# Angles in their own group, maxima by transposes, values first in the last period, and the last layer norm in the experts' block

### What is the reference?

```python
x = normal(8, 3, 512, 192)                       # 8 sequences of 512 tokens
# 1. embedding: sines and cosines of 2*pi*x*freq (6 bands), times W (192 columns)
h = einsum('bnf,of->bno', concat([sin(xb), cos(xb)]).reshape(b, n, -1), W)
# 2. attention, 12 heads of 16, and a layer norm
h = layernorm(h + softmax(q @ k.T / 4) @ v @ w_proj.T + b_proj)
# 3. 8 experts, top 2, capacity 1280 slots each; y = buf + w2 @ (silu(g) * u)
y_tok = y.reshape(E * cap, D)[didx]
out = (cw[:, None] * y_tok).reshape(N, TOP_K, Dx).sum(axis=1)
h = layernorm(h + out)
```

### What was edited?

There are four parts. VectorE forms an angle in the group in which ScalarE rounds it, from the third group on; the first two groups form one each and pass the rest on. The last quarter of a sequence's normalisation moves behind the angles of the second group, and in the last period behind the first pass. The maxima are turned by transposes in place of matmuls with the identity. In the last period ScalarE copies the values before it issues its 24 transfers. The combine becomes the end of the experts' block: its loads, sums and norms follow on each engine's own stream, its result is written in place, and three sequences' rows lie in a region that the first block used.

```diff
--- before.py
+++ after.py
@@ -99,6 +99,7 @@
 H_AT = 0
 QK_STEPS = {2: 0, 3: 1, 5: 2}
 LATE_ROWS_AT = 1
+EARLY_F = 3
 EMBED_AT = NPV - B_SLOTS
 
 
@@ -179,13 +180,13 @@
         flat = early[:, :, :].rearrange("p c s -> p (c s)")
         w13_first = flat[:, 0:3 * 2 * HID].rearrange("p (k n) -> p k n", k=3)
         w2_first = flat[:, 6 * HID:6 * HID + HID // P * D].rearrange("p (c n) -> p c n", n=D)
-        firsts = (nws, w13_first, w2_first)
+        later = flat[:, 7 * HID + HID // 2:7 * HID + HID // 2 + EARLY_F * TILES * TOPK * D]
+        firsts = (nws, w13_first, w2_first, later)
         tok_attention(nc, x, fband, wtok, wqkv, wproj, gate, nw, w13, w2, consts, buf, ybuf, h1d, cst, early,
                       firsts, gap_all, kept_all)
         h1_all = sb("h1_all", [P, BATCHES * TILES, D])
         cw = sb("cw", [P, BATCHES * TILES, TOPK])
-        experts(nc, w13, w2, buf, ybuf, h1d, cst, firsts, h1_all, cw, gap_all, kept_all)
-        combine(nc, ybuf, out, cst, h1_all, cw)
+        experts(nc, w13, w2, buf, ybuf, h1d, out, cst, firsts, h1_all, cw, gap_all, kept_all)
 
 
 def tok_attention(nc, x, fband, wtok, wqkv, wproj, gate, nw, w13, w2, consts, buf, ybuf, h1d, cst, early,
...
@@ -607,7 +608,7 @@
 
                 if not is_first(i) and not is_last(i):
                     residual, normed, turned, scaled, picked, placed = tail(i - 1, i)
-                later, coming_steps = [], []
+                later, behind = [], []
                 for g, two, some in twos(i):
                     coming, later = later, []
                     for kind, u in two:
@@ -622,21 +623,18 @@
                             (residual, turned, picked, placed)[u]()
                             if u < 2:
                                 later.append((normed, scaled)[u])
-                    if g == 1 and not is_first(i):
-                        normalise(i - 1, QUADS - 1)
                     for part in coming:
                         part()
-                    made = steps_made(g, some)
-                    for e in coming_steps + (made[0:1] if g == 0 else []):
+                    steps = behind + steps_made(g, some)
+                    now, behind = (steps[:1], steps[1:]) if g < 2 else (steps, [])
+                    for e in now:
                         which, step = step_of(bt, nxt, e + 1)
                         if which is not None:
                             angle(which, step)
-                    coming_steps = made[1:] if g == 0 else made
-
-                for e in coming_steps:
-                    which, step = step_of(bt, nxt, e + 1)
-                    if which is not None:
-                        angle(which, step)
+                    if g == 1 and not is_first(i) and not is_last(i):
+                        normalise(i - 1, QUADS - 1)
+                if is_last(i):
+                    normalise(i - 1, QUADS - 1)
                 if bt is not None:
                     transposed(bt)
                     rest(bt, 0)
@@ -762,14 +760,6 @@
                 nc.scalar.activation(high[:, g, :], raw[:, g % 2, :], ACT.Copy).then_inc(high_in, 1)
 
             def attention(i, bt, nxt):
-                if is_last(i):
-                    act.wait_ge(low_in, 3 * i + 3)
-                    for g in range(1, QUADS):
-                        for to, w, s, jh, n, src in pieces:
-                            if jh:
-                                first, at = w * 64 + jh * 32 + s * HD, 64 * s + HD * n
-                                act.dma_start(to[at:at + HD, 2 * g + jh, :].bitcast(F32),
-                                              src[first:first + HD, g, :].bitcast(F32)).then_inc(qk_spread[g], 16)
                 for g, two, some in twos(i):
                     if ("v", 0) in two:
                         for kind, x in two:
@@ -778,6 +768,14 @@
                             nc.scalar.activation(v[:, 2 * x:2 * x + 2, :, 0:HD],
                                                  p[:, :, 0:D].rearrange("p t (h d) -> p t h d", d=HD), ACT.Copy
                                                  ).then_inc(left[place(i, u)[0]], 1)
+                        if is_last(i):
+                            act.wait_ge(low_in, 3 * i + 3)
+                            for g in range(1, QUADS):
+                                for to, w, s, jh, n, src in pieces:
+                                    if jh:
+                                        first, at = w * 64 + jh * 32 + s * HD, 64 * s + HD * n
+                                        act.dma_start(to[at:at + HD, 2 * g + jh, :].bitcast(F32),
+                                                      src[first:first + HD, g, :].bitcast(F32)).then_inc(qk_spread[g], 16)
                     for e in steps_made(g, some):
                         make(bt, nxt, e)
                     if ("t", 1) in two:
@@ -931,7 +929,7 @@
             def maxima_rows(x, done):
 
                 for t in range(TILES):
-                    last = nc.tensor.matmul(side[0:32, 1, t * P:(t + 1) * P], mx[x][:, t, :], ident, start=True, stop=True)
+                    last = nc.tensor.transpose(side[0:32, 1, t * P:(t + 1) * P], mx[x][:, t, :], ident)
                 last.then_inc(done, 1)
 
             def values(i, x):
...
@@ -1137,6 +1135,23 @@
         sg_in, av_in, ah_in, al_in = sem("sg_in"), sem("av_in"), sem("ah_in"), sem("al_in")
         y_full, rest_in, y_in = sem("y_full"), sem("rest_in"), sem("y_in")
         y_out = [sem(f"y_out{s}") for s in range(2)]
+        f_low = sb("f_low", [P, BATCHES - EARLY_F, TILES, TOPK, D])
+        f_early = later.rearrange("p (b t k d) -> p b t k d", t=TILES, k=TOPK, d=D)
+        r = h1_all[:, :, :].rearrange("p (b t) d -> p b t d", t=TILES)
...
+        def f_of(b):
+
+            return f_early[:, b] if b < EARLY_F else f_low[:, b - EARLY_F]
+
         ident = cst[:, C_ID:C_ID + P]
         block = ctx.enter_context(nc.Block())
 
@@ -1180,6 +1195,16 @@
             with sp.Fori(1, E // 2 - 1) as ep:
                 pair(ep, True)
             pair(E // 2 - 1, False)
+
+            for s in range(2):
+                sp.wait_ge(y_out[s], 32 * NG * E // 2)
+            for b in range(BATCHES):
+                sp.dma_start(f_of(b).rearrange("p t k d -> p t (k d)"),
+                             ybuf.rearrange("(b t p k) d -> b p t (k d)", t=TILES, p=P, k=TOPK)[b]).then_inc(got[b], 16)
+            for b in range(BATCHES):
+                sp.wait_ge(res_in, b + 1)
+                sp.dma_start(out[b].rearrange("(t p) d -> p t d", p=P), r[:, b, :, :]).then_inc(written, 16)
+            sp.wait_ge(written, BATCHES * 16)
 
         @block.tensor
         def _(pe):
@@ -1313,6 +1338,24 @@
                 pair(ep, True)
             pair(E // 2 - 1, False)
             leave(E // 2 - 1, PG - 1)
+
+            def square(b):
+
+                act.wait_ge(less_in, b + 1)
+                for m in range(TILES):
+                    last = nc.scalar.activation(f_of(b)[:, m, 0, :], r[:, b, m, :], ACT.Square, bias=less[:, b, m:m + 1],
+                                                accum_out=squares[:, b, m:m + 1])
+                last.then_inc(squares_in, 1)
+
+            square(0)
+            for b in range(BATCHES):
+                if b + 1 < BATCHES:
+                    square(b + 1)
+                act.wait_ge(shift_in, b + 1)
+                for m in range(TILES):
+                    last = nc.scalar.activation(r[:, b, m, :], r[:, b, m, :], ACT.Identity,
+                                                scale=rstd[:, b, m:m + 1], bias=shift[:, b, m:m + 1])
+                last.then_inc(res_in, 1)
 
         @block.vector
         def _(dve):
@@ -1408,6 +1451,21 @@
             pair(E // 2 - 1, False)
             leave(E // 2 - 1, PG - 1)
 
+            dve.wait_ge(kept_h1, 1)
+            for b in range(BATCHES):
+                dve.wait_ge(got[b], 16)
+                for k in range(TOPK):
+                    for m in range(TILES):
+                        if k:
+
+                            dve.wait_ge(sum_step, b * TOPK * TILES + m + 1)
+                        nc.vector.scalar_tensor_tensor(
+                            out=r[:, b, m, :], in0=f_of(b)[:, m, k, :], scalar=cw[:, b * TILES + m, k:k + 1],
+                            in1=r[:, b, m, :], op0=ALU.mult, op1=ALU.add,
+                            accum_out=sums[:, b, m:m + 1] if k else None).then_inc(sum_step, 1)
+                dve.wait_ge(sum_step, (b + 1) * TOPK * TILES)
+                nc.vector.tensor_scalar(less[:, b, :], sums[:, b, :], -1.0 / D, None, ALU.mult).then_inc(less_in, 1)
+
         @block.gpsimd
         def _(pool):
             def write(ep, m):
@@ -1426,60 +1484,12 @@
             pool.wait_ge(h1_got, 16)
             pool.wait_ge(weight_step, 6)
             for t in range(NT):
-                nc.gpsimd.tensor_scalar(h1_all[:, t, :], h1_all[:, t, :], keepw[:, t:t + 1], 1.0, ALU.mult, ALU.mult)
```

(61 more changed lines are left out.)

### What did one profiled run look like?

How to read it: one execution, slowest core, us unless ns; L and a number is a source line. 1 busy time by engine, 2 the same in 40 slices (tenths; PEclk the granted TensorE clock), 3 DMA queues, 4 the chain that set the end, 5 groups by cost and what they waited for, 6 DMA issues and landing times. The chain is left out here.

```text
span 1521.7 us, 23794 instructions
## 1 busy us (share of the span) xinstructions
PE 1330.8 (87%) x8416; PEld 1100.2 (72%) x8416; DVE 919.5 (60%) x1606; ACT 816.9 (54%) x1270; POOL 217.9 (14%) x244
## 2 busy tenths in 40 slices
PE   7989899989989998998999899947736998999960
PEld 7988758848875884886588488613236998999960
DVE  7337637746863874685387468347625675666635
ACT  6535565465456547545754754431505665666637
POOL 0000000200120030012003001200220253222223
PEclk9989999999989999998999999975757999999985
DMA  8630011012011110201111010020106333332107
GB/s 341 267 61 16 22 32 46 30 33 51 27 42 36 50 39 17 60 12 42 42 45 42 19 45 11 24 60 23 62 32 234 107 94 109 115 103 58 51 28 246
DMA packets 66803, 105.55 MB, mean 69 GB/s; under 512 B 24689, under 2 KB 45279, under 8 KB 65202
## 3 DMA queue, kind: packets, MB, share of 16 engines
q1 hardware_dynamic: 58770, 91.06, 19.3%
q0 software_dynamic: 6912, 12.63, 2.4%
q10 hardware_dynamic: 1056, 1.00, 0.3%
HBM read 52.46 MB, written 34.68 MB: 57 GB/s over the span
## 5 line engine op out<-in xcount | busy, mean ns | idle before, releaser
L866 PE MATMUL tokacc<-wk,early 128*128 128x192 f32 x3456 | 599.1, 331 | 11.9 <-ACT early L728 10.4
L866 PEld LDWEIGHTS tokacc<-wk,early 128*128 128x128 f32 x3456 | 561.6, 191 | 49.2 <-issue 35.7
L619 DVE TENSOR_REDUCE mx<-pair 128x2 f32<-128x1024 f32 x192 | 225.9, 1217 | 92.3 <-PE pair L954 89.7
L801 ACT ACTIVATE pr<-pair 128x1024 f32<-128x1024 f32 x192 | 185.2, 1041 | 84.7 <-PE pair L995 84.5
L728 ACT ACTIVATE early<-early 128x1024 f32<-128x1024 f32 x112 | 114.5, 1022 | 188.5 <-DVE early L457 188.1
L440 DVE SCALAR_TENSOR_TENSOR early<-early,fb 128x1024 f32<-128x1024 f32 x96 | 122.6, 1277 | 110.9 <-ACT early L717 109.5
L1208 PE MATMUL psG<-zz,w13h 128*128 128x256 f32 x960 | 170.7, 286 | 0.0
L717 ACT ACTIVATE early<-early,fb 128x1024 int32<-128x1024 f32 x96 | 109.7, 1144 | 97.6 <-PE tokacc L866 92.6
L1208 PEld LDWEIGHTS psG<-zz,w13h 128*128 128x128 f32 x960 | 138.2, 192 | 0.0
L1208 PE MATMUL psG<-zz,w13l 128*128 128x256 f32 x640 | 128.9, 283 | 0.0
L954 PE MATMUL pair<-kx,qx 48*128 48x512 f32 x384 | 88.0, 501 | 37.3 <-DVE mx L619 23.7
(11 more groups left out here) (138 smaller groups left out, 1588.9 us busy)
## 6 DMA issues: line engine op xcount, KB each, us to landing
early<-in_x SPq DMA_DIRECT2D x16, 512.0 KB, 3.8
slot_rows<-pr SPq DMA_DIRECT2D x4, 1930.0 KB, 16.0
zin<-slot_rows SPq DMA_DIRECT2D x40, 193.0 KB, 2.4
pick_out<-osb SPq DMA_DIRECT2D x8, 768.0 KB, 19.1
early<-in_w SPq DMA_DIRECT2D x4, 1536.0 KB, 6.6
w13r<-in_w SPq DMA_DIRECT2D x4, 1536.0 KB, 6.9
f<-pick_out SPq DMA_DIRECT2D x8, 768.0 KB, 9.9
wk<-in_wtok SPq DMA_DIRECT2D x9, 576.0 KB, 9.8
```

Of the source, the lines that this page charges most:

```text
L619: nc.vector.tensor_reduce(mx[x][:, t, k:k + n + 1:n], p[:, :, :], AX.X, ALU.max, negate=True).then_inc(left[place(i, unit(i, ("a", u)))[0] ...
L801: nc.scalar.activation(pr[:, n % 2, 2 * j:2 * j + 2, :], p[:, :, :], ACT.Exp, scale=HD ** -0.5).then_inc(left[place(i, u)[0]], 1)
L866: last = nc.tensor.matmul(tokacc[:, t, 0:D], feat[:, slot % RING_F, m * SEQ + t * P:m * SEQ + (t + 1) * P], wk[:, kt, :], start=(slot == 0 ...
```

### How fast was the old version?

| | |
|---|---|
| median of 3 runs | 1523.39 us (1522.93 to 1527.37) |
| profiled execution, its time and its span | 1523.59 us, 1521.7 us |
| TensorE busy | 1330.8 us (87%) |
| VectorE busy | 919.5 us (60%) |
| ScalarE busy | 816.9 us (54%) |
| GpSimd busy | 217.9 us (14%) |
| TensorE idle before the transposes of h, released by ScalarE's copy of h | 22.5 us, 8 times |
| TensorE idle before the first pass, released by VectorE's maxima | 23.7 us, 38 times |
| TensorE idle before the first pass, released by ScalarE's copy of the values | 13.6 us, once |
| matmuls of the maxima | 23.8 us busy, 128 records |

### Did it help?

Run time went down by 3.0%.

The kernel takes 1478.53 us (median of 4 runs, 1471.97 to 1483.51), before 1523.16 us; the ratio is 0.9699, 95% interval 0.9657 to 0.9742, some 45 us less. The profiled execution took 1483.51 us with a span of 1481.6 us, the longest of the four, so the two traces show 40.1 us of it.

What follows compares the result with a forecast made beforehand. Matmuls were taken to bound TensorE's first pass in a period, except at its end, where the copy of h decides. Terms of 17, 7, 16 and 5 us sum to 45, 42 kept: 1481 us, range 1468 to 1498.

Steps and rivals of the forecast that it cites:

- The copy of h: End of the first pass: with sines no longer waiting for a late angle, about 2.5 us less in seven periods, 17 us.
- waits that reappear: Allowance on the sum: 42 of 45 us kept, since some may reappear as waits of ScalarE's exponentials.
- Transposes of the maxima: Eight matmul records become four, about 0.5 us less, sixteen times; 7 us after some slack.
- The last period: TensorE's 13.6 us wait for values and a 4.8 us normalisation leave the path, about 2 us return: 16 us.
- The price of the later transfers: Last period: about 2 us come back where later heads wait for transfers now issued later.
- Scatter to first load: At the end, of 8.3 us between last scatter and the combine's first load, about 5 us go.
- The way in which it could have been slower: VectorE's twelve angles hold up the next maxima by 0.69 us each in seven periods: 58 us, about 1539 us; slower 0.03.

### Why was the prediction right?

The time of 1478.5 us lies 2.5 us under the forecast of 1481, inside the range of 1468 to 1498. The main cause of the gain is the angles' earlier place, and second the order of work in the last period. With the angles a group late again, and the middle periods' normalisation ahead of them as before, the kernel took 1504.7 us, a ratio to the kernel before of 0.9862 against 0.9699, which times 1523 us makes 25 us. With the transfers alone put back ahead of the values the ratio was 0.9788, 14 us; with the last period's normalisation alone put back among the maxima 0.9746, 7 us. The joined last block shows 5 us in the traces. That sums to 51 us against 45 measured; each of the first three is uncertain by some 8 us, so 7 us alone is not clear of the noise.

- **The copy of h, 17 us forecast.** h is the embedding of the next sequence, which TensorE transposes once in each period, a period being one sequence's turn. The step was that ScalarE's last sines wait for a late angle and delay the copy of h, so that TensorE pauses. That was right: TensorE's waits for the copy fell from 22.5 to 3.0 us, and with the old order of angles and normalisation they were back at 22.5, with the seven periods 15.5 us longer (897.4 against 881.9). That the size came out near the forecast is in part luck. The forecast kept 3 us for waits that reappear, but 17.5 us reappeared: 10.2 at the projection behind attention, since VectorE now forms angles ahead of maxima that it needs, and 7.3 for exponentials. With the waits for maxima, the waits sum to 49.6 us in the new kernel and to 54.4 us with the old order, only 4.8 us more. Most of the rest came from TensorE's clock, which was no term of the forecast. The same matmuls kept TensorE busy 850.4 us with the late angles and 841.4 us without, and it stood idle 6.5 us longer. Near the transposes of h the clock falls to its lower level, 1.2 of 2.4 GHz. Length times missing share of the clock was 33.4 us over the seven periods with late angles and 20.3 us without. What sets the length of such a stretch is not shown: two neighbouring periods with the same 3.5 us wait for h took 132.9 and 130.0 us, at 0.95 and 0.97 of the full clock.
- **The new waits at the projection are not 10 us to be had.** With one angle moved to a later group they vanished, but waits of the first pass, in which VectorE finds the maxima, grew by 4.3 us. A period in which both kernels had the full clock took 125.4 us against 126.7. The four periods after it kept 129.7 to 129.8 us, at a clock of 0.96 against 0.97, and the time was 1484.5 us.
- **Transposes of the maxima, 7 us forecast.** Records halved, 0.61 us for 1.06 us per call, as forecast. Whether the kernel's time gained by it is not shown. Of the middle periods at full clock, one with transposes took 126.7 us and one with matmuls 127.5 us: 0.8 us for the 0.9 of two calls. Yet with matmuls throughout, the seven periods took 3.6 us less (878.3 against 881.9), while most middle periods ran at a clock of 0.99 with matmuls and 0.97 with transposes. The last period took 3.1 us more, and the one time taken is 1484.9 us, 6.3 us above the new kernel's median. The Trainium skill, "TensorE: Matmul & The Clock Gate", section on PE-mode transpose, says that transpose mode "doesn't count as PE-busy the same way". The profile of all transposes against all matmuls points that way, but does not show it: with matmuls only in the second pass the kernel was no faster (1478.8 us), with periods from 126.9 to 131.2 us at clocks from 1.00 to 0.96.
- **The last period, 16 us forecast, 19.6 measured.** TensorE's wait of 13.6 us for the values is gone; putting the 24 transfers first again cost 12.8 us of the period. The price of the later transfers was one wait of 1.07 us, where 2 us were allowed for. The normalisation of 4.8 us among the maxima was worth 3.1 us of the period when it was put back. About as much as the remaining 3 us came back when the maxima were turned by matmuls again, 3.1 us in one profile; how two calls in this period are worth so much was not looked into.
- **Scatter to first load, 5 us forecast.** The distance from the last scatter to the first load fell from 9.3 to 2.3 us, 7.0 in place of 5. Of that 1.8 us were given back between the last transfer and the end of the span; why the program ends later behind its last transfer was not tried.
- **The way in which it could have been slower**, 58 us of angles ahead of the maxima, did not come: the new waits of TensorE behind maxima at the projection are 10.2 us, and those in the first pass fell, from 23.7 to 16.6 us.

### What carries over to other kernels?

Where one engine forms inputs a step late and another's copy closes a stage, look at that last step: the whole stage waits for it, while the average shows little. Do not price such a change by TensorE's waits alone. Here 4.8 us fewer waits came with 15.5 us less time, as the clock was higher too, and elsewhere 0.9 us less idle time in a period brought nothing, as the clock was lower: compare periods at the same granted clock, and read the clock of each stage beside its waits. When an engine issues many transfers in a row, put the one short operation that TensorE waits for ahead of them; here that was worth 12.8 us.
